# Token tiles 4 to 15 loaded on POOL's queue: a two-layer transformer block on eight Trainium2 cores

**Profiler page.** One profiled execution on the slowest core, in us unless ns is written; L12 is line 12 of the kernel. 1 busy time (PEld: TensorE's weight loads), 2 busy tenths in 40 slices (PEclk: granted clock), 3 DMA queues, 4 the chain that ended last, 5 costly groups with the idle time before them and its releaser, 6 DMA issues.

```text
span 1450.3 us, 25936 instructions; the slowest of 8 cores (1444.8 to 1450.3 us)
## 1 busy us (share of the span) xinstructions
PE 1387.2 (96%) x8417; PEld 725.6 (50%) x8576; DVE 626.8 (43%) x1555; ACT 509.0 (35%) x883; POOL 50.6 (3%) x65
## 2 busy tenths in 40 slices
PE   3779999999999999999999999999999999999997
PEld 3544555555555555555555554554444444444443
DVE  4785333233333333333333333324454447566664
ACT  2424533534435344335345342452121222122222
POOL 1000000000000000000000001001000000000000
PEclk9999999999999999999999999999999999999999
DMA  9994814324135044154142246869942263233332
GB/s 192 233 214 72 102 24 59 45 44 59 25 58 67 16 66 59 23 66 56 27 59 42 44 63 88 113 113 173 187 105 78 88 103 88 88 102 116 89 95 95
DMA packets 188304, 124.48 MB, mean 86 GB/s; under 512 B 123664, under 2 KB 173456, under 8 KB 186256
## 3 DMA queue, kind: packets, MB, share of 16 engines
q1 hardware_dynamic: 135488, 79.79, 24.2%
q0 software_dynamic: 52688, 43.03, 21.8%
HBM read 119.67 MB, written 16.78 MB: 94 GB/s over the span
## 4 chain that ended last, share of the span: by engine, by line
PE 91%; DMA 3%; DVE 3%; issue 2%; ACT 1%; SPq 0%; DVEq 0%; POOL 0%; ACTq 0%; POOLq 0%
PE PS L516 41%; PE PS L701 15%; PE PS L611 15%; PE PS L597 8%; PE PS L578 8%; DMA R<-wqkv 2%; DVE sst L759 1%; DMA R<-R 1%; PE PS L712 1%; PE PS L724 1%; PE PS L536 1%; DVE R L775 1%; SPq L329 0%; PE PS L494 0%; ACT R L1026 0%
## 5 line engine op out<-in xcount | busy, mean ns | idle before, releaser
L516 PE MATMUL PS<-R 128*128 128x512 bf16 x2867 | 722.8, 380 | 4.6 <-issue 0.3
L1026 ACT ACTIVATE R<-PS,cbuf 128x512 bf16<-128x512 f32 (+3 forms) x640 | 383.4, 622 | 490.7 <-PE PS L578 481.3
L516 PEld LDWEIGHTS PS<-R 128*128 128x128 bf16 x2976 | 280.0, 98 | 280.5 <-issue 2.1
L701 PE MATMUL PS<-R 128*128 128x512 bf16 x998 | 226.5, 379 | 1.1
L611 PE MATMUL PS<-R 128*128 128x512 bf16 x1002 | 221.8, 379 | 1.9 <-DVE R L799 0.7
L578 PE MATMUL PS<-R 128*128 128x384 bf16 (+2 forms) x639 | 201.8, 348 | 2.4 <-ACT R L1026 1.5
L597 PE MATMUL PS<-R 128*128 128x129 bf16 x2176 | 165.4, 220 | 12.0 <-DMA R<-R 5.4
L597 PEld LDWEIGHTS PS<-R 128*128 128x128 bf16 x2176 | 141.8, 98 | 68.6 <-issue 16.7
L611 PEld LDWEIGHTS PS<-R 128*128 128x128 bf16 x1024 | 99.8, 98 | 119.6 <-issue 1.4
L701 PEld LDWEIGHTS PS<-R 128*128 128x128 bf16 x1024 | 98.9, 98 | 115.0
L807 DVE TENSOR_TENSOR R<-R,cbuf 128x128 bf16<-128x128 bf16 x256 | 56.4, 221 | 196.3 <-ACT R L1026 193.0
(11 more groups left out here) (57 smaller groups left out, 482.7 us busy)
## 6 DMA issues: line engine op xcount, KB each, us to landing
R<-wqkv POOLq DMA_DIRECT2D x32, 768.0 KB, 14.4
R<-x SPq DMA_DIRECT2D x16, 1024.0 KB, 7.6
R<-x SPq DMA_DIRECT2D x32, 512.0 KB, 5.1
out<-R SPq DMA_DIRECT2D x15, 1024.0 KB, 3.9
R<-w_out POOLq DMA_DIRECT2D x16, 512.0 KB, 13.3
R<-weightT POOLq DMA_DIRECT2D x8, 1024.0 KB, 39.7
R<-R SPq DMA_TRANSPOSE x152, 3.4
out<-R SPq DMA_DIRECT2D x4, 256.0 KB, 2.3
```

What stands on the lines that cost most here:

```text
L516: ins = e.matmul(to, wbf[:, w:w + 128], R1[:, x:x + 512], start=(c == 0), stop=(c == 15))
L701: e.matmul(to, x2T[t % 2][:, 128 * c:128 * c + 128], wT[:, 2048 * c + 512 * f:2048 * c + 512 * f + 512], start=(c == 0), stop=False)
L1026: e.activation(slot(x)[:, o:512], bank(score_bank(x))[:, o:512], AF.Exp, bias=EBIAS, scale=1.0).then_inc(exp_done)
```

**Old kernel.**

- median of 3 runs: 1453.06 us (1451.62 to 1456.2)
- profiled execution, its time: 1451.87 us
- profiled execution, span of the slowest core (core 4): 1450.3 us
- spans of the 8 cores: 1444.8 to 1450.3 us
- PE busy: 1387.2 us, 96% of the span
- DVE busy: 626.8 us, 43%
- ACT busy: 509.0 us, 35%
- POOL busy: 50.6 us, 3%
- PE's share of the chain that ended last: 91%

**Computes.**

```python
x = x + _layernorm(_L0_attn_ref(_layernorm(x, axis=-1), L0_attn_w_qkv, L0_attn_w_out), axis=-1)
x = x + _layernorm(_L0_ffn_ref(_layernorm(x, axis=-1), L0_ffn_weight, L0_ffn_lora_A, L0_ffn_lora_B, L0_ffn_router_w), axis=-1)
...
qkv = x @ w_qkv                                          # x is normed, 2048 x 2048
scores = jnp.einsum('bqhd,bkhd->bhqk', q, k)             # q scaled, causal mask, softmax
out = jnp.einsum('bhqk,bkhd->bqhd', attn, v).reshape(b, s, HIDDEN)
return out @ w_out
```

**Modification.** The loads of tiles 4 to 15 leave SP's queue: POOL issues them behind the two halves of head 1's weights, on semaphores of their own, each as before when its staging buffer has been normed. On SP's queue tile 2 now waits for the first half of head 0's weights, and the wait of tile 4 for the second half is gone. The steps of statistics, norms and turns are moved: the norms of a place are at step 5 or before it from place 2 on, place 2 norms two tiles (three before), place 5 two (one before), and PE turns tiles 4 to 7 one or two steps later.

```diff
--- before.py
+++ after.py
@@ -70,15 +70,15 @@
 STEPS_UNIT = 12
 STEPS_LAST = 12
 
-LN_STEPS = {(1, 2): (4, 0), (1, 3): (4, 1), (1, 5): (5, 0), (1, 6): (5, 1),
-            (1, 9): (6, 0), (1, 10): (6, 1), (2, 1): (7, 0), (2, 2): (7, 1)}
-
-X_STATS = {(0, 11): 4, (1, 3): 5, (1, 6): 6, (1, 9): 7,
-           (2, 2): 8, (2, 5): 9, (2, 9): 10, (3, 0): 11, (3, 5): 12,
-           (4, 0): 13, (4, 5): 14, (5, 0): 15}
-X_NORM = {(1, 0): 4, (1, 4): 5, (1, 7): 6, (1, 11): 7,
-          (2, 3): 8, (2, 6): 9, (2, 10): 10, (3, 2): 11, (3, 7): 12,
-          (4, 2): 13, (4, 7): 14, (5, 2): 15}
+LN_STEPS = {(1, 4): (4, 0), (1, 5): (4, 1), (1, 7): (5, 0), (1, 8): (5, 1),
+            (1, 10): (6, 0), (1, 11): (6, 1), (2, 2): (7, 0), (2, 3): (7, 1)}
+
+X_STATS = {(0, 11): 4, (1, 3): 5, (1, 6): 6, (1, 8): 7,
+           (2, 1): 8, (2, 4): 9, (3, 0): 10, (3, 3): 11,
+           (4, 1): 12, (4, 4): 13, (5, 1): 14, (5, 4): 15}
+X_NORM = {(1, 1): 4, (1, 4): 5, (1, 7): 6, (1, 11): 7,
+          (2, 2): 8, (2, 5): 9, (3, 1): 10, (3, 4): 11,
+          (4, 2): 12, (4, 5): 13, (5, 2): 14, (5, 5): 15}
 
 
 def x_tiles_of(i):
@@ -214,7 +214,9 @@
 
 
         ld_const = sem("ld_const")
+
         ld_x = [sem("ld_x%d" % s) for s in range(4)]
+        ld_y = [sem("ld_y%d" % s) for s in range(4)]
 
         ld_w = [[sem("ld_wa0"), sem("ld_wa1")], [sem("ld_wb0"), sem("ld_wb1")]]
         ld_wo = [sem("ld_wo%d" % q) for q in range(4)]
@@ -313,16 +315,17 @@
 
             return 16 * (n // 2 + 1)
 
+        def load_x(e, t):
+            if t >= 4:
+                e.wait_ge(xn_done, 2 * (t - 3))
+
+            e.dma_start(out=xstage[t % 4],
+                        in_=x_in[128 * t:128 * t + 128, :],
+                        max_dma_last_dim=2048
+                        ).then_inc(ld_x[t] if t < 4 else ld_y[t % 4], 16)
+
 
         def sp_program(e):
-            def load_x(t):
-                if t >= 4:
-                    e.wait_ge(xn_done, 2 * (t - 3))
-
-                e.dma_start(out=xstage[t % 4],
-                            in_=x_in[128 * t:128 * t + 128, :],
-                            max_dma_last_dim=2048).then_inc(ld_x[t % 4], 16)
-
             def turn_tokens(t):
                 b, o = t // 4, 128 * (t % 4)
                 e.wait_ge(xn_done, 2 * t + 2)
@@ -384,11 +387,12 @@
                             ).then_inc(st_out[t % 2], 16)
 
             e.dma_start(out=cbuf[:], in_=consts_t.ap()).then_inc(ld_const, 16)
-            for t in range(8):
-                if t == 4:
-
-                    e.wait_ge(ld_w[0][1], 16)
-                load_x(t)
+
+            for t in range(4):
+                if t == 2:
+
+                    e.wait_ge(ld_w[0][0], 16)
+                load_x(e, t)
             for i in range(NU + 1):
                 if i >= 1:
                     turn_v(i - 1)
@@ -402,8 +406,6 @@
                 for t in x_tiles_of(i):
                     if t >= PE_TILES:
                         turn_tokens(t)
-                    if t + 4 < NT:
-                        load_x(t + 4)
             turn_att(NU - 1)
             for q in range(3, 2 * NT - 1):
                 load_xr(q)
@@ -441,6 +443,9 @@
                         in_=wqkv[h, 1024 * hh:1024 * hh + 1024, :]
                         .rearrange("(x p) f -> p x f", p=128)
                     ).then_inc(ld_w[hh][p], 16)
+                if h == 1:
+                    for t in range(4, NT):
+                        load_x(e, t)
 
 
             for q in range(4):
@@ -754,7 +759,10 @@
 
         def dve_program(e):
             def x_statistics(t):
-                e.wait_ge(ld_x[t % 4], 16 * (t // 4 + 1))
+                if t < 4:
+                    e.wait_ge(ld_x[t], 16)
+                else:
+                    e.wait_ge(ld_y[t % 4], 16 * (t // 4))
                 for f in range(4):
                     ins = e.bn_stats(bn(t % 2, f),
                                      xstage[t % 4][:, 512 * f:512 * f + 512])
```

**Effect.** Change in run time: +1.0%.

The changed kernel takes 1470.18 us (median of 6 runs) against 1452.66 us before; the ratio is 1.0105, with a 95% interval of 1.0086 to 1.0124, so it is about 15 us slower.

What follows compares the result with a forecast made beforehand. PE was taken to bound the kernel nearly everywhere, waiting for token-tile work between 30 and 130 us. Gains of 2.5 + 3 + 3 less 2, or 6.5 us, gave 1447 us, range 1440 to 1455 us.

Steps and rivals of the forecast that it cites:

- "No loads on that queue" takes waits away: Place 3, SP's queue: with one tile less ahead and no loads, most of PE's 3.33 us wait for v's transpose goes.
- The work of every engine stays and moves only in time: Whole kernel: the change leaves every engine's work as it is and moves only when it is done; no size given.
- With two tiles instead of three in place 2 about 2.5 us of wait and 3 us of lower clock go: Place 2, PE behind DVE's norms: about 2.5 us of wait and some 3 us of lower clock should go.
- Later turns hide nothing that counts: Place 1: later turns hide waits like 2.70 us, but DVE paces norms of tiles 4 to 7; none counted.
- At the start the sum is nothing: First loads: head 0's weights a little earlier (PE waited 1.15 us), tile 2 a little later; nothing in sum.
- Tile 4 comes 1 to 3 us late behind head 1's weights: Place 1: tile 4 lands behind head 1's weights, 1 to 3 us late, and DVE's chain with it.
- POOL's queue alone is too slow for tiles 4 to 7: Place 1: tiles 4 to 7 late, DVE holds up some 10 us, 1457 us; slower by over 0.3% had chance 0.14.

Runs made afterwards that it cites:

- loads and turns kept apart: The changed kernel, but SP turns tile t (8 to 11) only once the load of tile t + 4 has landed; 1469.91 us, 1.0125 to before.

**Why the prediction was wrong.**

The forecast was 1447 us, faster; measured were 1470.18 us, and by the ratio 1.0105 the change is 15 us slower. In a few words the sum was: 5.5 us saved in place 2 (a place is the loop's turn for one head and block of four token tiles) by norming two tiles there and not three, 3 us saved on a wait for the transpose of v, and 2 us lost because tile 4 lands late.

**The main cause is that loads of token tiles on POOL's queue run beside the transposes on SP's queue and stretch them.** A norm of tile t frees the staging buffer for tile t + 4 and releases the turn of tile t at the same moment. On one queue the turn went first and the load behind it: in the kernel before, transposes landed in 4.3 to 5.2 us and loads in 5.9 to 6.6 us (medians of a core). On two queues both start at once: in the changed kernel they took up to 16.7 and 21.2 us, the turns of tokens alone 8.0 us and more in the median of every core, and PE waited 3.8 to 22.3 us at place 4 for the turned tokens and then ran for a while at a granted clock of 0.50 (read on two cores, with a wait of 4.27 and of 22.29 us). With the new queue and first loads but the old steps the kernel lost 1.22% by itself, and there the three cores without a long wait took 1451.7 to 1455.3 us, the five with one 1460.3 to 1472.4 us. With tiles 8 to 15 back on SP's queue, behind the turns, the landings fell to 4.3 to 4.9 us and 6.2 to 7.7 us, PE's longest wait fell to 4.0 us, and the mean core's span fell from 1463.1 to 1457.0 us. The metric is the slowest of eight cores, so one core with a 20 us wait is enough.

It is the largest of three parts, and not by much. Of the 14.8 us that the mean core lost, 5.7 us come with the new steps alone (1448.3 to 1454.0 us), 3.0 us more with tile 2's wait and tiles 4 to 7 on POOL's queue (1457.0 us), and 6.1 us with tiles 8 to 15 there as well (1463.1 us). On the slowest core the parts do not simply add up: without the new steps the changed kernel was no faster (1471.38 us), because long waits on single cores set its time.

The Trainium skill, in "DMA: Bandwidth & Descriptors", section "Queues, rings and completion order", says that each of the 16 engines takes turns between the queues that have work for it, a packet at a time. The traces agree as far as they go: on core 6 from 80 to 135 us the time of a packet of the transposes' queue was 64 ns with the overlap (73.0% of 16 times 55 us, over 10078 packets) and 23 ns with loads and turns kept apart (38.5%, 14656), that of one of the loads' queue 282 against 191 ns. The turns between the queues themselves are seen in no run.

Step by step:

- *"No loads on that queue" takes waits away.* This is the first step that failed. The prediction took 3 us as gained, because what stood on SP's queue held up the transpose of v, and put at nothing what the load would run beside on its new queue. The 3.33 us wait for v did go on that core (0.29 us after), but a wait for turned tokens of 4.27 us came a few microseconds later on the same core, and the overlap cost the mean core 6.1 us.
- *The work of every engine stays and moves only in time.* The compute engines have the same instructions; but the packets of the DMA engines took longer, 64 against 23 ns for the transposes' queue of one core.
- *With two tiles instead of three in place 2 about 2.5 us of wait and 3 us of lower clock go.* This is the second step that failed. It was right where it looked: PE was busy for all of 80 to 90 us at full clock. But with the new steps alone the kernel was slower by 0.42%, some 6 us. The waits for DVE fell from 14.2 to 2.2 us on core 0 and those for ACT rose from 2.3 to 16.2 us; the granted clock from 45 to 165 us went from 0.97 to 0.93. ACT's program has the root of a tile, which waits for the tile's statistics, ahead of exponentials and copies: on core 0 a root waited 4.98 us, and PE 4.11 us for the copy behind it. That the other waits for ACT arise the same way is read from the order of the work and not tested. The prediction looked at DVE's queue and not at ACT's.
- *Later turns hide nothing that counts.* Right in that nothing was gained, and a little worse: on core 0 with the new steps alone, 6.2 us of waits of the turns for DVE became 1.7 us, but their waits for ACT's copies rose from 1.4 to 8.0 us.
- *At the start the sum is nothing.* Wrong by about 3 us: tile 2's statistics began at 27.5 us against 22.0 us (medians of the cores). PE's wait of 1.15 us for head 0's weights did go, but its projections began at 32.72 us and not at 28.80 us (core 4). Without tile 2's wait the mean core was 2.6 us shorter, though the slowest core's time stayed within the spread of the longer waits.
- *Tile 4 comes 1 to 3 us late behind head 1's weights.* The size was about right by luck: on core 4 its statistics began at 46.37 us, 1.4 us later than before, but after the copies of the first place, which began late with tile 2, and not after a load.
- *The way to the other side: POOL's queue alone is too slow for tiles 4 to 7.* Not so: in the changed kernel DVE waited for a load of tile 4 or a later one on two cores only, 0.3 and 0.9 us. And with loads and turns kept apart, later loads on POOL's queue landed in 6.2 to 7.5 us.

Two points stay open: why core 6 met landings of over 20 us where core 4 met 8, and how the slowest core's 15 us divide exactly, since with tiles 8 to 15 back on SP's queue two executions took 1462 us and two 1475 and 1477 us, and that order was not measured with the old steps.

**What to carry to other kernels.**

Moving a transfer to an idle queue does not give it an idle path: ask which transfers share its release, since those will now start with it, and which of them something waits for. On one in-order queue the short, urgent transfer can be put ahead of the long one; on two queues that order is lost, and restoring it with a wait on the long one was no cheaper here: the loads of 6 to 7 us in front of the turns left PE waits of 5.9 to 7.5 us on every core. When work on an in-order engine is moved to other steps, read the queues of all engines that take part in it, here ACT's roots in front of its exponentials, and not only the one that was full.

**What the runs showed of the hardware.**

- A 1 MB load on the software queue and a transpose of a token tile on the hardware queue, 6.2 to 7.5 us and 4.2 to 4.3 us when kept apart (medians of a core), took up to 21.2 and 16.7 us when several ran together. The DMA engines then looked full and moved little: from 105 to 130 us on core 6 after, the packet times of the queues add up to 1.22 of the 16 engines' time, and 106 GB/s were moved; on core 4 before, from 100 to 110 us, the share was 1.08 at 220 GB/s.
- How far they stretch varies by core in the same program and execution: 8.4 us for the loads on one core and 16.7 us on another, with the old steps and the new queue.
- PE's granted clock fell in a long wait and was slow to come back: on core 6 after, PE idled for 22.29 us until 132.08 us; the granted clock was 0.62 from 110 to 120 us, 0.50 (1.2 of 2.4 GHz) from 120 to 135 us, through the first 3 us of new work, and 0.87 from 135 to 140 us. A wait of 4.27 us on core 4 was followed by 0.50 from 107.7 to 110 us, 0.72 from 110 to 115 us and 1.00 from 115 to 120 us.
